# Small attentions: three rounded score products stacked into one block-diagonal matmul per head pair

### What is the reference?

```python
# layers 1 and 3; B=2, L=1024, S=77, H=16, E=16
q = (layernorm(x) @ Wq + bq).reshape(B, L, H, E)
k = (ctx @ Wk + bk).reshape(B, S, H, E)
v = (ctx @ Wv + bv).reshape(B, S, H, E)
scores = einsum('blhe,bshe->bhls', q, k)
A = softmax(scores / sqrt(E), axis=-1)
out = einsum('bhls,bshd->blhd', A, v).reshape(B, L, H * E)
x = x + tanh(g_xattn[l]) * (out @ We + be)
```

### Which lines change?

For layers 1 and 3 the high and low parts of the scaled keys are computed in compact form (128 x 2 x 77 for each batch), and DMAs place them in a block-diagonal operand of 98 partitions: rows 0 to 31 hold the high part of a pair of heads, rows 32 to 63 the low part, rows 64 to 95 the high part again, and rows 96 and 97 the high and low part of the product of query bias and key. The queries of a tile are computed without their bias, split, and written by three DMAs on chip into a stack of 98 partitions: high, high, low, and two rows of ones. One matmul of 98 partitions by 154 columns then gives the scores of two heads, eight matmuls a tile. Projection of queries runs two tiles ahead of the scores instead of one, the output projection three tiles behind them instead of two, and the order on each engine is changed accordingly. The expert weights of layer 3's feed-forward part, one DMA of 6528 KB before, are loaded in 17 pieces during attention 3, on the same queue as its restacked queries, and the two DMAs of W1 and W2 come behind the restacking of tiles 2 and 3 in attention 1. The weights of the query projection are stored in another order of columns, and separate semaphores are merged into shared ones.

```diff
+            kz[l] = rounded(f"kz{l}", base, 0, [ZROWS, B * HK])
+            zq[l] = [rounded(f"zq{l}{p}", base, B * HK + p * 1024, [ZROWS, 1024]) for p in range(2)]
+            kf[l] = slab[:, B * HK:B * HK + KW]
+            kh[l] = rounded(f"kh{l}", base, B * HK + KP, [P, KW])
+            kl[l] = rounded(f"kl{l}", base, B * HK + 2 * KP, [P, KW])
+            cf[l] = slab[0:8, B * HK + 3 * KP:B * HK + 3 * KP + KW]
+            ch[l] = rounded(f"ch{l}", base, B * HK + 4 * KP, [8, KW])
+            cl[l] = rounded(f"cl{l}", base, B * HK + 5 * KP, [8, KW])
+        c_rows = {l: nc.dram_tensor(f"bias_scores{l}", (2, B, KD, 8, SK), F32, kind="Internal").ap() for l in (1, 3)}
...
         def take_small_keys(act, src, l, t):
-            keys = by_batch(src[:, 0:B * SK])
-            for j in range(8):
-                h = 8 * t + j
-                last = act.activation(scratch[l]["KB"][:, :, h * SK:(h + 1) * SK], keys, ACT.Identity,
-                                      bias=kbias[l][:, t, j:j + 1], scale=kscale[:, j:j + 1])
+            return act.activation(by_chunk(kf[l])[:, :, t, :], by_batch(src[:, 0:B * SK]), ACT.Identity,
+                                  bias=kb4[l][:, t:t + 1], scale=0.25)
+        def by_chunk(ap):
+            return ap.rearrange("p (b t k) -> p b t k", b=B, t=KD)
+        def project_bias(pe, dst, l):
+            for t in range(KD):
+                last = pe.matmul(by_chunk(dst[0:8, 0:KW])[:, :, t, :], qbm[l][:, t, :], by_chunk(kf[l])[:, :, t, :],
+                                 start=True, stop=True)
             return last
+        def take_bias(act, src, l):
+            return act.copy(cf[l], src[0:8, 0:KW])
...
+        KEY_DMAS = 3 * 4 * 2 + 1
+        def query_ones(pool, l, before, count):
+            pool.wait_ge(before, count)
+            pool.wait_ge(ld["keys"], 16 * {1: 1, 3: 2}[l] * KEY_DMAS)
+            for p in range(2):
+                pool.memset(zq[l][p][96:98, :].bitcast(F32), 1.0).then_inc(set_s["kz_zero"], 1)
+            pool.wait_ge(set_s["kz_zero"], {1: 4, 3: 6}[l])
+        def place_keys(sp, l):
+            wait(sp, ld["keys"], {1: 0, 3: 16 * KEY_DMAS}[l])
+            sp.wait_ge(set_s["key_hi"], {1: 2, 3: 4}[l])
+            sp.wait_ge(set_s["key_lo"], {1: 2, 3: 4}[l])
+            for n, part in enumerate((ch[l], cl[l])):
+                sp.dma_start(c_rows[l][n].rearrange("b t j k -> j (b t) k"),
+                             part[:].bitcast(F32).rearrange("j (c k) -> j c k", k=SK)).then_inc(ld["rows_out"], 16)
+            sp.wait_ge(set_s["kz_zero"], {1: 1, 3: 2}[l])
+            for g, part in enumerate((kh[l], kl[l], kh[l])):
+                for i in range(4):
+                    for u in range(2):
+                        src, dst = 32 * i + 16 * u, 32 * g + 16 * u
+                        to = kz[l][dst:dst + 16, :].bitcast(F32).rearrange("p (c m k) -> p c m k", m=8, k=SK)
+                        sp.dma_start(to[:, :, 2 * i + u, :],
+                                     part[src:src + 16, :].bitcast(F32).rearrange("p (c k) -> p c k", k=SK)
+                                     ).then_inc(ld["keys"], 16)
+            sp.wait_ge(ld["rows_out"], {1: 32 + 32, 3: 32 + 32 + 32 + 32}[l])
+            sp.dma_start(kz[l][96:98, :].bitcast(F32), c_rows[l].rearrange("n b t j k -> n (b t j k)")
+                         ).then_inc(ld["keys"], 16)
+        def stack_queries(sp, l, t):
+            p, before = t % 2, tiles_before[l]
+            sp.wait_ge(q13["hi_done"], before + t + 1)
+            sp.wait_ge(q13["lo_done"], before + t + 1)
+            wait(sp, a_s[l]["s_ready"], 3 * (t - 1))
+            wait(sp, ld["stacked"], 48 * (before + t))
+            if t == 0:
+                sp.wait_ge(ld["keys"], 16 * 2 * KEY_DMAS)
+            for g, part in enumerate((qT_hi[l][p], qT_hi[l][p], xT_lo[p])):
+                sp.dma_start(zq[l][p][32 * g:32 * g + 32, :].bitcast(F32).rearrange("r (i c) -> r i c", i=4),
+                             part[:].bitcast(F32).rearrange("p a b -> p (a b)")).then_inc(ld["stacked"], 16)
...
+        def load_expert(sp, e):
+            at = expert_place(e) * EW
+            wait(sp, ld["experts"], 16 * e)
+            sp.dma_start(ew_raw[:, at:at + EW], moe_in[1][:, at:at + EW]).then_inc(ld["experts"], 16)
...
         UNITS = 6
         AHEAD = 3
+        ATT_AHEAD = 4
+        QUERY_BANK = {1: TR34[1], 2: TR34[1], 3: TR34[0]}
...
+        def query_high(act, l, t, p, src):
+            act.wait_ge(q13["q_ready"], tiles_before[l] + t + 1)
+            act.copy(qT_hi[l][p][:], src[:, 0:D].rearrange("p (a b) -> p a b", a=KD)
+                     ).then_inc(q13["hi_done"], 1)
+        def query_low(dve, l, t, p, src):
             s = a_s[l]
-            act.wait_ge(s["tr_filled"], tr.up())
-            for j in range(KD):
-                last = act.activation(qT_hi[l][p][:, j, :], src[:, j * P:(j + 1) * P], ACT.Identity,
-                                      bias=qb[l][:, j:j + 1])
-            last.then_inc(s["hi_done"], 1)
-        def query_low(dve, l, t, p, src):
-            s = a_s[l]
-            dve.wait_ge(s["hi_done"], t + 1)
-            for j in range(KD):
-                last = dve.scalar_tensor_tensor(xT_lo[p][:, j, :], src[:, j * P:(j + 1) * P], qb[l][:, j:j + 1],
-                                                qT_hi[l][p][:, j, :].bitcast(F32), ALU.add, ALU.subtract)
-            last.then_inc(s["tr_copied"], 1)
+            dve.wait_ge(q13["hi_done"], tiles_before[l] + t + 1)
+            dve.tensor_tensor(xT_lo[p][:], src[:, 0:D].rearrange("p (a b) -> p a b", a=KD),
+                              qT_hi[l][p][:].bitcast(F32), ALU.subtract).then_inc(q13["lo_done"], 1)
...
-                parts = [(k, max(h0, 8 * k), min(h1, 8 * k + 8)) for k in range(KD)
-                         if max(h0, 8 * k) < min(h1, 8 * k + 8)]
-                for k, a, z in parts:
-                    for i, (q_, key) in enumerate(three((qT_hi[l][p], xT_lo[p]), (kb_hi[l], kb_lo[l]))):
-                        last = pe.matmul(bank[j][:, (a - h0) * SK:(z - h0) * SK], q_[:, k, :],
-                                         key[:, bass.ds(col + (a - h0) * SK, (z - a) * SK)],
-                                         start=(k, a, z) == parts[0] and i == 0,
-                                         stop=(k, a, z) == parts[-1] and i == 2, skip_group_check=True)
+                for m in range(h0 // 2, h1 // 2):
+                    at, a = (m % 4) * 2 * P + (m // 4) * P, (2 * m - h0) * SK
+                    last = pe.matmul(bank[j][:, a:a + 2 * SK], zq[l][p][:, at:at + P],
+                                     kz[l][:, bass.ds(col + a, 2 * SK)], start=True, stop=True)
                 last.then_inc(s["s_ready"], 1)
...
             def step(t, p):
                 first = isinstance(t, int) and t == 0
                 if has(t):
-                    pe.wait_ge(s["tr_copied"], 2 if first else tr.n)
+                    if first:
+                        pe.wait_ge(set_s["kz_zero"], {1: 4, 3: 6}[l])
+                    pe.wait_ge(ld["stacked"], 48 * (tiles_before[l] + t + 1))
+                    for j in range(3):
+                        scores(t, p, j)
+                if has(t - 3):
+                    project(t - 3, tr.n - 3 * has(t - 2) - has(t + 1))
                 if first:
-                    xn_unit = tr.n
-                elif has(t + 1):
-                    pe.wait_ge(s["xn_ready"], t + 2)
-                    transposes(pe, s, tr, [(xn[1 - p][:, k * P:(k + 1) * P], P) for k in range(KD)], TR34)
-                    xn_unit = tr.n
-                if has(t):
-                    scores(t, p, 0)
-                    scores(t, p, 1)
+                    att_queries(pe, l, tr, 1, tr.n, bank[TR34[tr.odd]])
+                if not first and (has(t - 1) or has(t - 2)):
+                    pe.wait_ge(s["tr_copied"], tr.n)
                 if has(t - 2):
-                    pe.wait_ge(s["on_ready"], t - 1)
+                    pe.wait_ge(q13["on_ready"], tiles_before[l] + t - 1)
                     transposes(pe, s, tr, [(onorm[:, k * P:(k + 1) * P], P) for k in range(nt)], TR34)
-                    on_unit = tr.n
+                if isinstance(t, int) and t == T + 1:
+                    project(T - 1, tr.n)
                 units = []
-                for j in range(3):
-                    if has(t) and j == 1:
-                        scores(t, p, 2)
-                    if has(t - 1):
-                        if j == 0 and isinstance(t, int) and t == 1:
-                            pe.wait_ge(pads_zero, {1: 4, 3: 6}[l])
-                        if j == 0:
-                            pe.wait_ge(s["exp_done"], t)
-                        transposes(pe, s, tr, [(prob[1 - p][:, k * P:(k + 1) * P], P) for k in range(*PT_CHUNKS[j])],
-                                   TR34)
-                        units.append(tr.n)
-                if has(t - 2):
-                    project(t, on_unit)
```

(120 more changed lines are left out.)

143 lines of the change are left out of this document (72 added, 71 removed).

### What did one profiled run look like?

One profiled execution on the slowest core, in us unless ns is written; L12 is line 12 of the kernel. 1 busy time (PEld: TensorE's weight loads), 2 busy tenths in 40 slices (PEclk: granted clock), 3 DMA queues, 4 the chain that ended last, 5 costly groups with the idle time before them and its releaser, 6 DMA issues.

```text
span 1091.4 us, 19407 instructions
## 1 busy us (share of the span) xinstructions
PE 1031.6 (95%) x6368; PEld 892.3 (82%) x6368; DVE 779.8 (71%) x1779; ACT 566.7 (52%) x1545; POOL 185.3 (17%) x265
## 2 busy tenths in 40 slices
PE   4986899999999999998999998999999999999998
PEld 4754567777999978887999987999778888888887
DVE  5786879998887855458888877788674675555544
ACT  3677755533555565557766754656533334233222
POOL 2242011101112052235111110233230010000000
PEclk9999999999999999999999999999999999999999
DMA  9401010002000000000000005000032121221120
GB/s 282 115 1 42 1 12 1 0 1 78 1 1 0 1 12 2 1 1 2 1 1 0 1 1 246 1 0 1 2 89 58 60 79 49 68 77 59 54 82 30
DMA packets 30380, 41.26 MB, mean 38 GB/s; under 512 B 13615, under 2 KB 19577, under 8 KB 29414
## 3 DMA queue, kind: packets, MB, share of 16 engines
q1 hardware_dynamic: 29437, 39.63, 11.5%
q10 hardware_dynamic: 873, 0.72, 0.3%
HBM read 37.80 MB, written 2.54 MB: 37 GB/s over the span
## 4 chain that ended last, share of the span: by engine, by line
PE 50%; DVE 3%; ACT 1%; DMA 0%; issue 0%; PEldq 0%; DVEq 0%; PEld 0%; ACTq 0%; SPq 0%
PE psum L2239 17%; PE psum L2250 8%; PE psum L1535 5%; PE psum L1511 5%; PE psum L1303 3%; PE psum L1274 3%; PE psum L384 2%; PE psum L1521 1%; PE psum L1552 1%; PE psum L1285 1%; PE psum L1214 1%; ACT work L1608 1%; PE psum L2194 0%; PE psum L1544 0%; DMA work<-expert_shares 0%
## 5 line engine op out<-in xcount | busy, mean ns | idle before, releaser
L309 POOL TENSOR_TENSOR rstd<-ve,mhalf 128x1 f32<-128x1 f32 x114 | 76.1, 668 | 542.3 <-DVE ve L304 542.2
L395 ACT COPY work<-psum 128x256 f32<-128x256 f32 (+2 forms) x241 | 99.2, 438 | 117.4 <-PE psum L384 110.6
L2321 ACT CAST h_hi<-work 128x512 fp32r<-128x512 f32 x68 | 42.2, 621 | 123.1 <-DVE work L2392 94.1
L384 PE MATMUL psum<-ident,work 128*128 128x128 f32 (+2 forms) x596 | 94.2, 280 | 9.8 <-ACT zone L611 3.5
L2382 DVE TENSOR_TENSOR work<-psum,work 128x512 f32<-128x512 f32 x68 | 46.9, 690 | 75.0 <-ACT work L2313 74.9
L384 PEld LDWEIGHTS psum<-ident,work 128*128 128x128 f32 (+2 forms) x596 | 72.5, 146 | 22.2 <-DVE xT_lo L1234 3.8
L2239 PE MATMUL psum<-x_hi,ew_hi 128*128 128x512 f32 (+1 forms) x272 | 87.3, 402 | 0.2
L2239 PE MATMUL psum<-x_lo,ew_hi 128*128 128x512 f32 (+1 forms) x272 | 85.6, 396 | 0.0
L2239 PE MATMUL psum<-x_hi,ew_lo 128*128 128x512 f32 (+1 forms) x272 | 84.9, 393 | 0.0
L1608 ACT ACTIVATE work<-psum,small 128x77 f32<-128x77 f32 x256 | 80.4, 349 | 3.8 <-DVE small L1646 3.3
L1772 PE MATMUL psum<-early,work 128*128 128x352 f32 x256 | 80.0, 466 | 1.4 <-ACT zone L611 0.9
(11 more groups left out here) (293 smaller groups left out, 2770.1 us busy)
## 6 DMA issues: line engine op xcount, KB each, us to landing
work<-expert_shares SPq DMA_DIRECT2D x64, 256.0 KB, 3.1
early<-in_experts_in SPq DMA_DIRECT2D x1, 6528.0 KB, 18.9
x<-in_x_in SPq DMA_DIRECT2D x4, 512.0 KB, 7.1
early<-in_W_in SPq DMA_DIRECT2D x2, 1024.0 KB, 6.1
out_x<-x SPq DMA_DIRECT2D x3, 512.0 KB, 4.3
early<-in_Wk SPq DMA_DIRECT2D x1, 1024.0 KB, 6.4
early<-in_Wq SPq DMA_DIRECT2D x1, 1024.0 KB, 8.9
zone<-in_Wv SPq DMA_DIRECT2D x1, 1024.0 KB, 13.2
```

What stands on the lines that cost most here:

```text
L309: pool.tensor_tensor(rstd[:, slot:slot + 1], ve[:, slot:slot + 1], mhalf[:, 0:1], ALU.pow).then_inc(s["rstd_ready"], 1)
L384: last = pe.transpose(dst[0:rows, at:at + n], src, ident[0:n, 0:n])
L395: act.copy(dst, src).then_inc(s["tr_copied"], 1)
```

### How fast was the old version?

| what | before |
|---|---|
| time, median of 3 runs | 1095.59 us (1094.64 to 1099.43) |
| profiled execution | span 1091.4 us, 19407 instructions |
| PE (TensorE matmul) busy | 1031.6 us, 95% |
| DVE (VectorE) busy | 779.8 us, 71% |
| ACT (ScalarE) busy | 566.7 us, 52% |
| POOL (GpSimd) busy | 185.3 us, 17% |
| chain that ended last, by engine | PE 50%, DVE 3%, ACT 1% |

### Did it help?

Change in run time: +1.5%.

| | before | after |
|---|---|---|
| time, median | 1095.37 us (4 runs, 1094.64 to 1099.43) | 1113.62 us (4 runs, 1106.3 to 1117.1) |
| ratio to before | 1 | 1.0147, interval 1.0125 to 1.0169 |
| span of the profiled execution | 1091.4 us | 1111.3 us |
| mean granted clock of TensorE in it | 0.992 | 0.968 |

A forecast was written before the change was run, and what follows sets the result against it. TensorE was taken as the limit in the small attentions, with VectorE ending near it. From 1095.6 us, 30 us saved over 32 tiles and 7 us added for the stage starts gave 1072 us, range 1061 to 1088.

The forecast's parts named there:

- The saving in the scores: Small attentions: eight score matmuls of 154 columns take 0.9 us instead of about 2.0, saving 1.1 us a tile on the path.
- a tile of 6.5 us: Small attentions: a tile falls from 7.45 to 6.5 us, TensorE and VectorE ending near each other; 30 us over 32 tiles.
- The clock was taken to stay at 1.00: Small attentions: TensorE's granted clock was read as 1.00 from 300 to 360 us; no term for a lower clock.
- The charge for the starts: First two tiles of each small attention: restacking is not hidden, costing 3 to 4 us a stage, 7 us together.
- The DMAs were hidden, as forecast: Steady-state tiles: three restacking DMAs take 3.5 us, hidden in the about 5 us that queries two tiles ahead leave.
- VectorE did not set the tile: Small attentions: VectorE, waiting for ScalarE's copy at the tile's start, needs some 6.3 to 6.5 us a tile.
- The strongest way to slower: Restacking DMAs queued with expert pieces land after 8.5 us, tiles take about 8 us, kernel 1120 us; chance of slower 0.05.

### Why was the prediction wrong?

The prediction was 1072 us, faster by 23; the kernel took 1113.62 us against 1095.37, slower by 1.5%. Two causes make the measured time. The gain of the shorter scores was eaten by the transposes, which now stand in a row and wait for ScalarE's copies: 1.07 us a tile saved, 1.02 us lost. And TensorE's clock fell to its lower level for some 41 us in the two attentions, by estimate 16 of the 19.9 us between the two spans.

- **The saving in the scores was right.** Eight matmuls of 154 columns were put at 0.9 us and took 0.93; the old scores took 2.0 us of a tile. Every tile at full clock got this 1.07 us.
- **The step that failed: a tile of 6.5 us.** The prediction took the new scores from the old tile and left every other TensorE term as it was, then added a little for VectorE. But the diff also moved these matmuls: the old order had scores between the transposes, and while they ran ScalarE emptied the two banks that the transposes share. In the new order 14 transposes stand in a row and take 2.45 us instead of 1.43, since each group waits for the copy of the group two before it. That is 1.02 us lost for 1.07 saved, and with 0.12 us more in the values, the output projection and the queries a tile at full clock went from 7.45 to 7.52 us. Over 32 tiles the miss against 6.5 us is 32.6 us. This is the main cause of the missing gain, and it was shown from both sides: the old kernel with nothing changed but its scores all ahead of the transposes went from 7.45 to 7.85 us a tile and from 1095.6 to 1106.2 us; the changed kernel with ScalarE's copies of the probabilities cut short went from 7.52 to 7.14 us a tile and from 1113.6 to 1097.1 us, while the same cut in the old kernel left it at 1097.5 us, within its interval of no change.
- **The clock was taken to stay at 1.00, and it did not.** This is a second step that failed. In the trace the mean clock over the two attentions is 0.92 (144 us) and 0.94 (148 us), which makes 2 x 0.08 x 144 + 2 x 0.06 x 148 = 41 us at 1.2 GHz, where the old kernel had 1.00 in both. Against tiles of the same work at full clock, the tiles touched by it are 10.9 us too long together in attention 1 and 5.4 us in attention 3 (9.59 against 7.62 us, 8.60 and 9.83 against 7.52), an estimate of 16 us. Half of these 41 us, three stretches of 7 us, lie in the middle of the stages. Useless matmuls of 0.8 us a tile in the waits left the tiles at 7.56 to 7.75 us, took the clock of the middle of attention 1 from 0.91 to 1.00, left no low stretch in the middle of either attention, and took the kernel from 1113.6 to 1103.4 us. So waits inside the tile that nothing fills, and not the DMAs, whose share was 0.23 before the filling and 0.25 with it, let the clock fall there; whether the waits count or TensorE's work in all, that run doesn't separate. With the short copies and no work added the clock of the middle of attention 1 was 1.00 as well, but one low stretch of 7 us stayed in attention 3. The Trainium skill, "TensorE: Matmul & The Clock Gate", section "A second HAM failure mode: psum-queue depth-cycling", tells of a kernel that cycles through PSUM banks and idles briefly between groups of matmuls until its clock swings between the two levels. This trace agrees: weight loads of the transposes wait 9.8 us in 32 places between 286 and 386 us, and the clock falls and recovers twice there. It isn't a matter of any wait, however: the old kernel with its scores first had two such waits a tile, of 0.23 and 0.26 us, at a clock of 1.00.
- **The other half of the low clock stands behind the restacking.** Two stretches of 10 us begin at 275 and 671 us, where TensorE had waited or was waiting for the DMAs of the first tiles (1.8 us until 273.6, 2.9 us until 671.6). With the waits in the tiles filled, and with short copies too, the first shrank to 3 us and the second stayed at 10. The charge for the starts had no term for it. That these waits let the clock fall is read from the order of events; no run took them away.
- **The DMAs were hidden, as forecast, though not by the forecast's numbers.** The three were put at 3.5 us together and took 4.6 us from the low part of the queries to the last landing; the two tiles of lead were said to leave about 5 us and left 6.6. So 2.0 us were to spare, and no tile of steady state waited. The charge of 7 us for the starts was near: the first tile of attention 1 is 1.3 us longer, attention 3 starts 2.6 us later, and its first tile is 3.3 us longer, of which the low clock has a part. Attention 1 starts no later at all, since FFN 0 ended 2.6 us earlier.
- **VectorE did not set the tile.** It was put at 6.3 to 6.5 us, but with shorter copies alone the tile fell to 7.14 us, so VectorE did not hold it at 7.52. It was not far behind, as weight loads of the transposes waited for it 1.6 us in three places between 286 and 386 us. Whether VectorE would hold it at 6.5 us was never reached.
- **The strongest way to slower was the wrong one.** It was the DMAs landing late, with 1120 us. That the measured time lies near it is luck: it came from the order of TensorE's own stream and from the clock.

What stays open: putting the new scores back between the transposes gave only 7.19 and 7.42 us a tile in turn at full clock and 1108.1 us, and its clock was as low as the changed kernel's although it waited less. Which pattern of waits lets the clock fall, and which doesn't, these runs don't say. A row of transposes is not enough by itself: with twelve in a row in the old kernel the clock stayed at 1.00.

### What carries over to other kernels?

Before a matmul group is made shorter or moved, look at what it hides: if it stands between transposes or products that go through a few PSUM banks, the time it took was also the time in which another engine emptied them, and it comes back as a wait. Take the term for the neighbours from a stretch in which they already run in a row, never from the interleaved one. When TensorE's limit turns from its own work to round trips with another engine, count on a lower granted clock as a second cost, and look at the clock row first.

### What did the runs show of the hardware?

- Two PSUM banks in turn passed one group of two to four transposes in about 0.5 us: five groups took 2.45 us with copies of 0.37 to 0.59 us, and still 2.08 us with three of the copies down to 0.19 to 0.21 us. The way back from ScalarE was short: a copy ended at 304.71 + 0.37 = 305.08 us, and the weight load that waited for it began at 305.13.
- Added matmuls made a kernel faster: with seven without use in each tile it took 10.2 us less, and the granted clock of the middle of attention 1 was 1.00 instead of 0.91.
- In tiles of 7.84 to 7.88 us with two waits of weight loads, 0.23 and 0.26 us, the clock stayed at 1.00 through both attentions; in tiles of 7.52 us with three, 0.23, 0.26 and 0.49 us, it fell again and again.
